# A two-layer conditioned convolution kernel: layer 0's opening in a new order, and a last pair stored by blocks

**Profiler page.** The page is one execution under the profiler, slowest core; times in us unless marked ns, Lnnn a source line. Parts: engine busy times, 40 slices in busy tenths (PEclk is TensorE's granted clock), DMA queues, the critical chain, the costliest instruction groups (busy, mean ns, idle before and its releaser), DMA issues.

```text
span 1511.2 us, 28301 instructions
## 1 busy us (share of the span) xinstructions
PE 1473.2 (97%) x9655; PEld 1384.0 (92%) x9655; DVE 994.1 (66%) x2378; ACT 716.3 (47%) x1607; POOL 461.0 (31%) x537
## 2 busy tenths in 40 slices
PE   5899999999999999999989999999999999999998
PEld 4688898999899888888979999999999999999998
DVE  7655667666655655555566776776776677677674
ACT  3444544555544455544534544544454454454452
POOL 2213323333233233323402322332332332332230
PEclk8899999999999999999999999999999999999999
DMA  5253344324423433443342243243234234324321
GB/s 109 84 143 91 80 112 111 93 77 112 112 79 90 112 91 77 111 111 108 114 126 82 72 111 104 63 111 110 69 99 111 82 84 111 92 75 111 103 64 70
DMA packets 54356, 145.99 MB, mean 97 GB/s; under 512 B 17233, under 2 KB 19345, under 8 KB 54306
## 3 DMA queue, kind: packets, MB, share of 16 engines
q1 hardware_dynamic: 53616, 144.96, 35.3%
q10 hardware_dynamic: 690, 0.37, 0.1%
HBM read 111.75 MB, written 33.55 MB: 96 GB/s over the span
## 4 chain that ended last, share of the span: by engine, by line
PE 95%; DVE 2%; issue 1%; ACT 1%; POOL 0%; DMA 0%; SPq 0%; DVEq 0%; POOLq 0%; ACTq 0%
PE bank L1503 48%; PE bank L1352 13%; PE bank L1354 13%; PE bank L1353 13%; PE bank L1657 4%; PE bank L1518 1%; PE bank L1551 1%; PE bank L1591 1%; PE bank L1576 1%; PE bank L1583 0%; DVE fw_l L1093 0%; DMA win<-in_L_cond_weights_dram 0%; PE bank L1411 0%; PE bank L1663 0%; DVE win L1099 0%
## 5 line engine op out<-in xcount | busy, mean ns | idle before, releaser
L1503 PE MATMUL bank<-fw_h,ct_h 128*128 128x512 f32 (+2 forms) x1280 | 456.9, 357 | 0.3 <-DVE xout L1063 0.3
L1503 PE MATMUL bank<-fw_l,ct_h 128*128 128x512 f32 (+2 forms) x1280 | 453.8, 354 | 0.0
L1503 PE MATMUL bank<-fw_h,ct_l 128*128 128x512 f32 (+2 forms) x1280 | 451.6, 353 | 0.0
L397 POOL COPY conv_buf<-edge 128x4 f32 (+1 forms) x128 | 21.6, 197 | 859.2 <-DVE tw L1195 846.9
L1503 PEld LDWEIGHTS bank<-fw_h,ct_l 128*128 128x128 f32 x1280 | 241.2, 188 | 21.3
L1503 PEld LDWEIGHTS bank<-fw_h,ct_h 128*128 128x128 f32 x1280 | 241.7, 189 | 17.3 <-issue 0.8
L1503 PEld LDWEIGHTS bank<-fw_l,ct_h 128*128 128x128 f32 x1280 | 241.6, 189 | 15.5
L388 POOL TENSOR_TENSOR d_l<-d_f,d_h 128x512 fp32r<-128x512 f32 x128 | 154.4, 1206 | 112.5 <-ACT d_h L579 112.3
L1352 PE MATMUL bank<-d_h,tw 128*128 128x256 f32 x640 | 181.9, 284 | 0.0
L1354 PE MATMUL bank<-d_h,tw 128*128 128x256 f32 x640 | 180.9, 283 | 0.0
L1353 PE MATMUL bank<-d_l,tw 128*128 128x256 f32 x640 | 180.3, 282 | 0.0
(11 more groups left out here) (233 smaller groups left out, 3099.4 us busy)
## 6 DMA issues: line engine op xcount, KB each, us to landing
xraw<-in_x_dram SPq DMA_DIRECT2D x32, 512.0 KB, 6.5
xres<-in_x_dram SPq DMA_DIRECT2D x32, 512.0 KB, 4.1
x_dram<-xout SPq DMA_DIRECT2D x32, 512.0 KB, 3.0
xraw<-x_dram SPq DMA_DIRECT2D x32, 512.0 KB, 6.2
xres<-x_dram SPq DMA_DIRECT2D x32, 512.0 KB, 4.1
out_dram<-xout SPq DMA_DIRECT2D x32, 512.0 KB, 2.9
xraw<-in_x_dram SPq DMA_DIRECT2D x32, 511.5 KB, 7.8
xraw<-x_dram SPq DMA_DIRECT2D x32, 511.5 KB, 7.6
```

The source lines that it names most:

```text
L1503: last = mm(ffn_ps[e][:, 0:cols.stop - cols.start], ctf((ct_h, ct_h, ct_l)[part], k), (fw_h, fw_l, fw_h)[part][:, k, cols], start=not k an ...
```

**Starting point.**

| what | before |
|---|---|
| time, median of 3 (range) | 1510.14 us (1509.53 to 1510.36) |
| the profiled execution's own time | 1512.97 us |
| its span | 1511.2 us |
| TensorE busy | 1473.2 us (97%) |
| VectorE busy | 994.1 us (66%) |
| ScalarE busy | 716.3 us (47%) |
| GpSimd busy | 461.0 us (31%) |
| granted TensorE clock, mean | 0.988 |

**Reference program.**

```python
def _layer(x, style, w, b, mw, mb, typ):          # four of these per conditioning stack
    s = style @ mw.T + mb                         # per sample scales
    weight = SCALE * w * s[:, None, :, None]
    demod = lax.rsqrt(jnp.sum(weight * weight, axis=(2, 3)) + EPS)
    weight = weight * demod[:, :, None, None]
    ...                                           # 'same', 'upsample' + blur, 'same', blur + 'downsample'
def _L0_ffn_ref(x, identity):
    return jnp.einsum('bsd,ed->bse', x, identity)
...
x = x + _L0_ffn_ref(_L0_cond_ref(x, cond, ...), L0_ffn_identity)   # x: 64 x 64 x 1024
x = x + _L1_ffn_ref(_L1_cond_ref(x, cond, ...), W_base, ...)       # + bias, + routed LoRA
```

**Patch.** In layer 0's opening:
- ScalarE makes half of the kernels' copies (`opening_kernels`), places w3's and the down filter's static forms and copies their high halves; VectorE no longer does. The turned kernels come ahead of the weight sums on TensorE, and go to banks 0 and 1.
- The first input is loaded behind one row block of the matrix, where it was behind four. GpSimd takes the first differences behind the first split.
- Stage v comes ahead of the first turns and of `ends_1`; the stages wait for `scales_made`; 14 of the 16 turn groups stand behind the first half of pair 0's convolution. Chunks 2 to 5 of pair 0 are turned to the other layout first, the outer chunks later; the first 12 products of pair 0's multiplication stand between turn groups, and `body_opening` spreads the other 36 over pair 1's stages.

At the end, the last pair's multiplication goes block by block, and each of the three blocks is stored by itself. In layer 1's opening two groups of high copies move ahead of `z_high(1)`.

```diff
 # sync engine
-                    for ec in range(4):
-                        load_f(ly, ec)
-                    load_x(ly, 0)
+                    load_f(ly, 0)
+                    load_x(ly, 0)
+                    for ec in range(1, 4):
+                        load_f(ly, ec)
...
-                sp.wait_ge(s["ffn_out"], ffn_outs(ly, NPAIR))
-                store(ly, NPAIR - 1)
                 if not n:
+                    sp.wait_ge(s["ffn_out"], ffn_outs(ly, NPAIR))
+                    store(ly, NPAIR - 1)
                     load_f(second, 2)
-            sp.wait_ge(s["stored"], stores(NPAIR))
+            for e, (lo, hi) in enumerate(BLOCKS[True]):
+                sp.wait_ge(s["ffn_out"], block_outs(ly, NPAIR, e))
+                sp.dma_start(rows(ly["out"])[NPAIR - 1, :, lo:hi], xout[:, lo:hi]).then_inc(s["stored"], 16)
+            sp.wait_ge(s["stored"], stores(NPAIR) + 16 * (len(BLOCKS[True]) - 1))
 # GpSimd
+                    if i == 1 and not ly["lora"]:
+                        neighbours(0)
                     pool.wait_ge(s["split_hi"], i + 1)
...
-                    neighbours(0)
                     split_low(0)
 # ScalarE
+            def opening_kernels():
+                act.wait_ge(layers[0]["s"]["w_load"], 32)
+                for l in (1, 3):
+                    for g in range(2):
+                        last = nc.scalar.copy(wk[:, l, :, g, :], w_in[:, l, :, :].rearrange("p i k -> p k i"))
+                    last.then_inc(zs["wk_side"], 1)
+            def opening_w3(ly):
+                act.wait_ge(zs["sta_zero"], 1)
+                act.wait_ge(ly["s"]["wt_ready"], 2)
+                for p in range(2):
+                    last = nc.scalar.copy(w3_st[half(p), p:p + 3, :], wt[half(p), 2, :, :])
+                last.then_inc(zs["st_made"], 1)
+                act.wait_ge(zs["st_made"], 1)
+                nc.scalar.copy(w3_h[:, :], w3_st.rearrange("p a c -> p (a c)")).then_inc(ly["s"]["split_hi"], 1)
+            def opening_down(ly):
+                act.wait_ge(zs["down_made"], 1)
...
                 if n == 0:
                     fw_high(0, 2)
-                    act.wait_ge(s["base_ready"], 2)
-                    w2_high(ly, 0)
...
+                    act.wait_ge(zs["scales_made"], 1)
                     v_high(0)
-                    prep_m4(ly, (0, 1))
-                    fw_halves(2)
-                    z_high(0)
-                    fw_halves(3)
                     x_high(ly, 0, 0)
                     x_high(ly, 0, 1)
...
 # VectorE
                 if n == 0:
+                    prep_lam2(ly)
                     ends_0()
                     prep_w2(ly)
+                    prep_blur_t(ly, link)
+                    w2_low(ly, 0)
                     prep_scales(ly)
-                    prep_w3(ly, link)
-                    prep_split(ly, slice(0, 1))
+                    prep_down(ly, link)
+                    opening_down(link)
                     prep_roots(ly, link)
                     prep_roots_2(ly, link)
                     prep_roots_3(ly, link)
+                    prep_lam3(ly).then_inc(zs["scales_made"], 1)
                     prep_tables(ly, link)
                     prep_tables_2(ly)
                     prep_tables_3(ly, link)
-                    w2_low(ly, 0)
-                    prep_blur_t(ly, link)
-                    prep_down(ly, link)
-                    prep_down_2(ly, link)
-                    prep_split(ly, slice(1, 2))
+                    dve.sem_inc(zs["scales_made"], 1)
                     v_low(0)
-                    prep_split(ly, slice(2, 3))
+                    prep_bias(ly, link, 0)
                     ends_1()
-                    fw_low(0, 2)
-                    prep_bias(ly, link, 0)
                     z_low(0)
...
 # TensorE
                 if n == 0:
-                    ends_1()
-                    weights(0, 2)
                     pe.wait_ge(s["split_ready"], 1)
                     stage_v(0)
+                    turn_weights(0, 2)
+                    ends_1()
+                    pe.wait_ge(zs["scales_made"], 2)
                     prep_bias(ly, 0)
-                    turn_weights(2, 3)
-                    rest(2)
                     pe.wait_ge(s["split_ready"], 2)
                     stage_u(0)
                     prep_bias(ly, 1)
-                    turn_weights(3, 4)
                     ends_2()
                     pe.wait_ge(s["split_ready"], 3)
                     stage_t(0)
-                    turn_weights(4, 5)
-                    rest(4)
                     prep_bias(ly, 2)
-                    turn_weights(5, 6)
+                    stage_conv(0, 0, True)
+                    turn_weights(2, 4)
+                    stage_conv(0, 1, True)
+                    turn_weights(4, 6)
                     ends_3()
-                    stage_conv(0, 0, True)
-                    weights(6, 8)
+                    turn_weights(6, 8)
+                    opening_turn(0)
                     ends_4()
-                    stage_conv(0, 1, True)
-                    weights(8, 12)
-                    stage_turn(0)
-                    weights(12, 16)
+                    turn_weights(8, 10)
+                    pe.wait_ge(s["fw_ready"], CHUNKS)
+                    ffn(ly, 0, 0, 12, True)
+                    turn_weights(10, 12)
+                    opening_turn(1)
+                    turn_weights(12, 16)
...
+            def body_opening():
+                stage_v(1)
+                ffn(ly, 0, 12, 20, True)
+                stage_u(1)
+                ffn(ly, 0, 20, 30, True)
+                stage_t(1)
+                ffn(ly, 0, 30, 44, True)
+                stage_conv(1, 0)
+                stage_conv(1, 1)
+                ffn(ly, 0, 44, 46, True)
+                stage_turn(1)
+                ffn(ly, 0, 46, 48, True)
...
-                    ffn(ly, NPAIR - 1, 0, 60)
+                    for e, k0, k1 in ((0, 0, 6), (1, 0, 6), (0, 6, 8), (1, 6, 8), (2, 0, 4)):
+                        ffn_block(NPAIR - 1, e, k0, k1)
                     turn_z(NPAIR - 1)
-                    ffn(ly, NPAIR - 1, 60, 72)
-                    ffn_ranks(NPAIR - 1)
+                    ffn_block(NPAIR - 1, 2, 4, 6)
+                    ffn_rank(NPAIR - 1, 0)
+                    ffn_rank(NPAIR - 1, 1)
+                    ffn_block(NPAIR - 1, 2, 6, 8)
+                    ffn_rank(NPAIR - 1, 2)
```

More of the change, by code:

```diff
@@ L73, in block_cols, with opening @@
     return slice(lo + (0 if first else NZ), hi + NZ), (NZ if first else 0)
[L76 to L83, removed]
+def opening(t, part):
+    return t.rearrange("p (b q) o -> p b q o", q=2)[:, (slice(1, 3), slice(0, 4, 3))[part]]
 def stores(pairs):
@@ L468, in prep_m13 @@
                 last.then_inc(ly["s"]["mst_ready"], 1)
+            def opening_kernels():
[14 more added lines that the diff above has]
+                act.wait_ge(zs["down_made"], 1)
+                for p in range(2):
+                    last = nc.scalar.copy(dn_st[half(p), p:5, :], down[half(p), p::2, :])
+                last.then_inc(zs["st_made"], 1)
+                act.wait_ge(zs["st_made"], 2)
+                nc.scalar.copy(dn_h[:, :], dn_st.rearrange("p a c -> p (a c)")).then_inc(ly["s"]["split_hi"], 1)
+                act.wait_ge(ly["s"]["w1_placed"], 1)
+                nc.scalar.copy(w1_h[:, :], w1_st.rearrange("p a c -> p (a c)")).then_inc(ly["s"]["split_hi"], 1)
             def prep_w1(ly):
@@ L550, in _ @@
                     prep_wt(ly, 1)
+                    opening_w3(ly)
+                    act.wait_ge(s["w2_acc"], 1)
+                    nc.scalar.copy(wsum_t[:, :, :], bank[7][0:C, :].rearrange("p (l o) -> p l o", l=NL)).then_inc(s["modt"], 1)
+                    act.wait_ge(s["base_ready"], 2)
+                    w2_high(ly, 0)
                     prep_m13(ly)
+                    prep_w1(ly)
                     prep_sqrt(ly)
-                    prep_w1(ly)
+                    opening_down(ly)
                 def fw_high(g0, g1):
@@ L638, in turned_high, with opening_high @@
                                            conv_ps[h][:, :].rearrange("p (k o) -> p k o", o=C)[:, ks, :]).then_inc(s["ct_hi"], 1)
+                def opening_high(part):
+                    for h in range(2):
+                        if part:
+                            act.wait_ge(zs["ct_rest"], h + 1)
+                        else:
+                            act.wait_ge(s["ct_acc"], h + 1)
+                        nc.scalar.copy(opening(ct_h[:, :, h, :], part),
+                                       opening(conv_ps[h][:, :].rearrange("p (k o) -> p k o", o=C), part)).then_inc(s["ct_hi"], 1)
                 def gate_exp(j):
@@ L650, in _ @@
                     fw_high(0, 2)
-                    act.wait_ge(s["base_ready"], 2)
-                    w2_high(ly, 0)
-                    if own(ly, 0):
-                        fw_own(0)
+                    act.wait_ge(zs["scales_made"], 1)
```

(150 more changed lines are left out.)

70 lines of the change are left out of this document (30 added, 40 removed).

**Estimate beforehand.** TensorE was taken to bound the kernel, with gains only in layer 0's opening and the tail: minus 13, plus 3, minus 2.8, minus 1.5, in sum 14.3 us less, 1495.8; forecast 1496 us, range 1487 to 1506.

**Outcome.** New time over old: 0.9955, so close to no change.

| what | before | after |
|---|---|---|
| time, median of 7 runs each (range) | 1510.74 us (1509.53 to 1513.02) | 1504.40 us (1502.18 to 1505.75) |
| ratio, 95% interval | | 0.9955 (0.9944 to 0.9966) |
| the profiled execution's own time | 1512.97 us | 1502.18 us |
| its span | 1511.2 us | 1500.4 us |
| TensorE busy | 1473.2 us (97%) | 1468.3 us (98%) |

The kernel became faster by 6.3 us of median, less than half of the 14 us forecast. The two profiled executions are 10.8 us apart, since the one of before was a long one of its kernel and the one of after the shortest of its seven: the traces show where time went, the medians how much.

The account below looks back on a forecast made before the run.

Parts of the forecast that it names:

- Layer 0's opening: Start up to pair 1's first product at 76.92 us: minus 13, plus 3 and minus 2.8 us were forecast here.
- Stage u about 5 us sooner: Layer 0's opening: VectorE goes straight to the scales, so the second stage starts about 5 us before its 34.11 us.
- the first convolution near 42 us: Layer 0's opening: waits for low halves go and turns move behind, so it starts near 42, not 55.13: minus 13 us.
- From the convolution to pair 1 21.8 us, plus 3 for four more turn groups: Layer 0's opening: 14 turns instead of ten, with four more low halves of VectorE at 0.70 us: plus 3 us.
- The twelve products done early gain 2.8 us: Between first convolution and pair 1: twelve products of the large multiplication, about 0.23 us each, fill waits: minus 2.8 us.
- The tail, minus 1.5 us: Kernel's end: two evictions of 0.49 and 0.43 us and two thirds of the store move ahead: minus 1.5 us.
- The slow side's reason: TensorE's strict queue order, holding at scales and late turns' low halves, keeps pair 1 at 80 us: 1514 us; slower 0.07.

**Why the prediction was right in direction and too large.**

**The main cause of the measured gain is in layer 1's opening, and the prediction gave it nothing.** Moving two groups of ScalarE's high copies ahead of its z copies took TensorE's wait there from 5.43 to 0.59 us. With these copies put back the changed kernel took 1508.12 us against 1503.07; with them alone moved, the kernel before took 1507.60 against 1511.45. So 3.85 to 5.05 us are theirs, about half of the gain or more (the whole change gained 6.34 us when first measured and 8.01 when run again). Two lines of the diff do it; the account of the change names them, and no term of the forecast stands for them.

**Layer 0's opening was forecast to give 12.8 us, and by the medians it gave about 2. This is why the forecast was too large.** Without layer 1's part the rest of the change gained 2.96 us, about 1.0 of it in the tail by the traces. Step by step:

- *Stage u about 5 us sooner, the first convolution near 42 us.* Right: 29.04 us instead of 34.11, and 40.17. VectorE still paid something for it: GpSimd now works beside its scale chain, first on the differences and then on the low halves of two filters, and three of VectorE's instructions that took 0.57, 0.42 and 0.42 us before took 1.58, 0.92 and 0.83 us, some 1.9 us in all. The Trainium skill (SBUF — State Buffer, "SBUF: two separate sides") says that VectorE operations with two SBUF inputs and GpSimd exclude each other for whole instructions on a shared pair of ports; the trace agrees, for the three have two such inputs, and the reciprocal between them, with one, kept its 1.74 us. No run took GpSimd's work away to see what it costs, but five traces with the new opening bear on it. In the two in which GpSimd's differences began first (at 19.79 and 19.63 us, ahead of VectorE's 19.87 and 19.82) both instructions of the pair beside them took some 1.6 us, and the convolution started at 42.15 and 41.76; in the three in which VectorE began first only the second did, and it started at 38.96 to 40.17.
- *From the convolution to pair 1 21.8 us, plus 3 for four more turn groups, with twelve products of the multiplication in its waits.* This step failed. It took 32.0 us (40.17 to 72.17), and 31.8 to 32.2 in three further executions with that order, where the forecast has 24.8. The products did not go into waits: idle times within the stretch were 5.06 us before and 5.72 after, by the timeline's brackets, and TensorE's occupied time grew from 16.7 to 26.3 us. Of these 9.6 us the third end correction is 3.8: it had stood ahead of the convolution, and the forecast has no term for it behind. The twelve products are 2.9, the four more turn groups 0.8 (the last turns of before had run at the lower level of the clock), and the convolution's first half 1.2, in this execution at a granted clock of 0.63 from 40.0 to 44.6 us; the rest, 0.9, is spread over the fourth end correction and pair 0's turn to the other layout. An early start was counted as a gain where it was mostly a new order. Of the waits there, 2.85 us stood behind the third end correction on VectorE; with the low halves moved ahead of it that wait went, and the kernel took 1501.55 us against 1503.07.
- *The twelve products done early gain 2.8 us.* This failed too. After pair 1's start the loop should have been 2.8 us shorter; it took 704.66 us to layer 1's opening against 704.56. TensorE had run ahead of its data: pair 2's input is loaded behind 13 parameter loads that follow the last turn group, and TensorE's wait ahead of the second half of pair 1's turn to the other layout grew from 1.20 to 3.54 us. From pair 1's start to that half it took 21.60 us before and 21.29 after, twelve products fewer or not. With this load issued ahead of the parameters the changed kernel took 1499.40 us instead of 1503.07, and the kernel before 1510.90 instead of 1511.45. So the change turned a nearly hidden load into the limit, and the opening's gain was tied to the end of the last turn group, which is only 4.75 us sooner.
- *The tail, minus 1.5 us: two evictions of 0.49 and 0.43 us and part of the store.* It gave 1.0 by the traces: 0.5 us less between the end of the last product and the end of the last eviction (0.54 against 1.06), and 0.5 us less from there to the span's end. The evictions were counted too high: before, the first of the three had already run beside the last of the products of the LoRA ranks, so less than two evictions stood behind the last product. The last block's store carries about a third of the bytes and lands in 2.1 us, where a whole one took 2.9.

**The slow side's reason was half right.** It feared that TensorE's strict order would hold at the low halves of late turns and that pair 1 would stay at 80 us. The holds came (2.85 us, then 0.58, 0.89 and 1.40 us at the late pairs of groups), but pair 1 still came sooner, at 72.17 us.

The wait on the load is read from a queue that does no arithmetic: 13 loads took from 71.17 to 82.14 us to issue, longer than the 7.3 us from the issue of pair 2's input to GpSimd's start on it. The Trainium skill (DMA: Bandwidth & Descriptors, "Issuing engines are not separate DMA queues") calls the time to initiate a transfer usually small beside the transfer itself. Load by load the trace agrees, with 0.42 to 0.64 us of issue against 2.7 to 6.0 us to landing, but for one load with 3.28 against 5.7. In one queue ahead of one input the thirteen issues add up all the same, to 11.0 us.

What stays open: the medians leave about 2 us for layer 0's opening, the first two traces 4.65. Other executions show how far one trace can be trusted here: the turn in layer 1's opening that starts at 781.48 us in the first trace of before and at 776.83 after came at 780.49 in another execution with the old opening, and at 779.02 and 775.85 in two with the new. The executions of one kernel differ by 2 to 5 us. Where the five traces with the new opening differ, it is most of all ahead of the first convolution (38.96 to 42.15 us); they come there in the order of the clock granted from 30 to 40 us (1.00 to 0.72). What sets that clock, and which of GpSimd and VectorE begins first, was not tried.

**What to carry to other kernels.**

Cost every line of a diff from its own stretch of the trace, the small one as well: a queue that stands idle while finished work waits behind its head (here 5.32 us of ScalarE) was worth more here than a rebuilt opening. When work is reordered, compare the busy time left behind a milestone (here the first convolution), not the milestone's own time. And before filling a wait with later work, follow the inputs of the step after it: if the next load's issue doesn't move, the work done early is handed back at that load, as here.

**What the runs showed of the hardware.**

- Pace fell behind a long wait. In layer 1's opening the granted clock from 788 to 808 us was 0.83 of full in the kernel before, and 1.00 with the two groups' copies alone moved. The eight turns right behind the 5.43 us idle took 1.95 us, those behind 0.58 us idle 1.32: the first ran partly at the lower of the two levels (1.2 GHz), the second at the upper (2.4 GHz). Windows of the kernel before and of that kernel (window, its length, then busy us (instructions) of TensorE, its weight loads, VectorE, ScalarE and GpSimd, the granted clock, the DMA share, GB/s):

```profile
788.00:808.00 20.00, 14.25 (x89) 13.47 (x88) 12.86 (x29) 9.93 (x22) 4.25 (x6) 0.83 0.20 58
```

```profile
788.00:808.00 20.00, 17.76 (x115) 16.83 (x115) 18.39 (x39) 11.99 (x26) 6.96 (x10) 1.00 0.32 80
```

  The wait isn't all that sets the pace: with the low halves moved ahead of the third end correction, one execution had a granted clock of 0.83 from 778 to 788 us, behind waits of 0.71 and 0.89 us, and the changed kernel one of 1.00 there, behind waits of 0.70 and 0.90 us.

- In the changed kernel the load of the router's values (0.1 KB) held the sync engine's queue for 3.28 us, those of the two 512 KB tables beside it for 0.43 and 0.44 us. Its size in bytes said nothing of the time that it took ahead of pair 2's input.
- Stores of a third of the bytes (159 to 177 KB) landed in 2.1 to 2.8 us, whole ones (512 KB) in 2.9.
- The time of an instruction depended on which engine began first: beside GpSimd's first differences, two VectorE instructions of one shape (128x384, two inputs) took 0.57 and 1.58 us where VectorE began first, and 1.69 and 1.56 where GpSimd did.
